# Input-side products of the two recurrence steps of a slot issued together, in alternating PSUM banks, in the last layer of a fused four-layer kernel

### What is the reference?

```python
def step(h, z_t):                                   # _L3_cond_ref, z = x of the layer before
    gate = jax.nn.sigmoid(h @ Wh.T + z_t @ Wz.T + b)
    h_new = jnp.tanh(h * leak + gate * z_t)
    return (h_new, h_new)
...
gate = jax.nn.silu(_bitlinear(x, w_gate))           # _L3_ffn_ref, INNER = 1024
up = _bitlinear(x, w_up)
return _bitlinear(gate * up, w_down)                # _bitlinear rounds its input to 8 bits, row by row
...
x = x + _L3_ffn_ref(_L3_cond_ref(cond_1024, x, ...), ...)
```

### What does the change do?

One `zw_pair(i)` takes the place of the two `zw_product` calls of a slot: it seeds 256 columns of a bank with the bias twice and runs 12 matmuls of 128 columns, for both steps of slot `i`. It is issued behind the second step of the slot before. Even slots accumulate in bank 0, odd ones in bank 1; the columns of a bank are now ordered (output half, step, sequence), so the gate's activation reads two pieces of 64 columns. The turned rounded tile goes to the upper half of the bank that the slot doesn't use, the down product to the upper half of the one it does use; the turn of the rounded tile no longer waits for the gate of the even step. From slot 34 on, the down result is turned into bank 2 in place of bank 3, and the turn of the inner activations after that slot waits for `aqt` in place of `x4`.

```diff
@@ w3_split @@
-bcols = vec[:, B3:B3 + KB].unsqueeze(2).to_broadcast([P, KB, N])
+bcols = vec[:, B3:B3 + KB].unsqueeze(2).to_broadcast([P, KB, 2 * N])
@@ l3_pe @@
+LAST_UP = NT + LAG["F2"]
+def turned_down(d):
+    apart = isinstance(d, int) and d + LAG["F3"] >= LAST_UP
+    return bank[2][:, 0:D] if apart else bank[3][:, 0:D]
-sums = lambda b, s: bank[s][:, b * N:(b + 1) * N]
+sums = lambda b, s, at: bank[at][:, (2 * b + s) * N:(2 * b + s + 1) * N]
-def zw_product(t, s):
+def zw_pair(i, at):
...
-    pe.matmul(bank[s][:, 0:KB * N], identb[:], flat(bias3[0]), start=True, stop=False)
-    pe.matmul(bank[s][:, 0:KB * N], identb[:], flat(bias3[1]), start=False, stop=False)
+    pe.matmul(bank[at][:, 0:2 * KB * N], identb[:], flat(bias3[0]), start=True, stop=False, skip_group_check=True)
+    pe.matmul(bank[at][:, 0:2 * KB * N], identb[:], flat(bias3[1]), start=False, stop=False, skip_group_check=True)
     for w, half in ((wzhi, 0), (wzlo, 0), (wzhi, 1)):
         for b in range(KB):
             for k in range(KB):
-                pe.matmul(sums(b, s), w[:, k, b * P:(b + 1) * P], zsp[:, half, k, bass.ds(t * N, N)], ...)
+                pe.matmul(bank[at][:, 2 * b * N:2 * (b + 1) * N], w[:, k, b * P:(b + 1) * P],
+                          zsp[:, half, k, bass.ds(i * 2 * N, 2 * N)], ...)
...
@@ l3_pe, slot @@
 if live:
-    step(2 * i, 0)
-    zw_product(2 * i + 1, 1)
+    step(2 * i, 0, par)
 if c is not None:
-    if live:
-        pe.wait_ge(sg("tg3"), 2 * i + 1)
     pe.wait_ge(sg("xq"), c + 1)
     for k in range(KB):
-        mm = pe.transpose(bankh[0][:, 2 * P + k * P:2 * P + (k + 1) * P],
+        mm = pe.transpose(bankh[1 - par][:, 4 * P + k * P:4 * P + (k + 1) * P],
...
-    if st["X4"] is not None:
-        pe.wait_ge(sg("x4"), st["X4"] + 1)
+    if not isinstance(i, int) or i <= LAST_UP:
+        if st["X4"] is not None:
+            pe.wait_ge(sg("x4"), st["X4"] + 1)
+    else:
+        pe.wait_ge(sg("aqt"), 2 * a_)
...
 if live:
-    step(2 * i + 1, 1)
+    step(2 * i + 1, 1, par)
 if st["Z"] is not None:
-    if c is not None:
-        pe.wait_ge(sg("xqt"), c + 1)
-    zw_product(2 * i + 2, 0)
+    zw_pair(i + 1, 1 - par)
...
-        mm = pe.matmul(bank[1][:, D:2 * D], aqt[par][:, b, :], wdq[:, b, :], ...)
+        mm = pe.matmul(bank[par][:, D:2 * D], aqt[par][:, b, :], wdq[:, b, :], ...)
...
-    if a_ is not None:
+    if not isinstance(i, int) or i < LAST_UP:
         pe.wait_ge(sg("aqt"), 2 * a_ + 2)
     else:
         pe.wait_ge(sg("x4"), st["X4"] + 1)
     for k in range(KB):
-        mm = pe.transpose(bank[3][:, k * P:(k + 1) * P], ot[par][:, k * P:(k + 1) * P], ident)
+        mm = pe.transpose(turned_down(d)[:, k * P:(k + 1) * P], ot[par][:, k * P:(k + 1) * P], ident)
@@ l3_act, gate @@
-act.activation(tg3.rearrange("p k n -> p (k n)"), bank[s][:, 0:KB * N], ACT.Tanh, scale=ginv)
+act.activation(tg3, bank[par][:, 0:2 * KB * N].rearrange("p (k s n) -> p k s n", k=KB, s=2)[:, :, s], ACT.Tanh, scale=ginv)
```

More of the change, by code:

```diff
@@ L1002, in groups_upto @@
         def groups_upto(t):
-            return t // CT + 1 if t < 12 else NT // 2
+            return t // CT + 1 if t < 14 else NT // 2
         wg = sb("wg", [P, KB, NH])
@@ L1597, in build @@
         ginv = wst[:, 12:13]
-        bias3 = [narrow(F16, area_s, 4096 + 64 * j, 64, KB, N) for j in range(2)]
+        bias3 = [narrow(F16, area_s, 4096 + 128 * j, 128, KB, 2 * N) for j in range(2)]
         wzhi, wzlo = (narrow(F16, area_s, 5632 + 256 * j, 256, KB, D) for j in range(2))
@@ L1728, in from_third @@
             return not isinstance(t, int) or t >= 2
+        LAST_UP = NT + LAG["F2"]
+        def turned_down(d):
+            apart = isinstance(d, int) and d + LAG["F3"] >= LAST_UP
+            return bank[2][:, 0:D] if apart else bank[3][:, 0:D]
         def l3_pe(pe):
-            sums = lambda b, s: bank[s][:, b * N:(b + 1) * N]
-            def zw_product(t, s):
[L1735 to L1738, removed]
+            sums = lambda b, s, at: bank[at][:, (2 * b + s) * N:(2 * b + s + 1) * N]
+            def zw_pair(i, at):
+                if isinstance(i, int):
+                    pe.wait_ge(sg("z_lo"), groups_upto(2 * i))
+                if from_third(i):
+                    pe.wait_ge(sg("tg3"), 2 * i - 2)
                 flat = lambda x: x.rearrange("p k n -> p (k n)")
-                pe.matmul(bank[s][:, 0:KB * N], identb[:], flat(bias3[0]), start=True, stop=False)
-                pe.matmul(bank[s][:, 0:KB * N], identb[:], flat(bias3[1]), start=False, stop=False)
+                pe.matmul(bank[at][:, 0:2 * KB * N], identb[:], flat(bias3[0]), start=True, stop=False, skip_group_check=True)
+                pe.matmul(bank[at][:, 0:2 * KB * N], identb[:], flat(bias3[1]), start=False, stop=False, skip_group_check=True)
                 for w, half in ((wzhi, 0), (wzlo, 0), (wzhi, 1)):
@@ L1744, in zw_product, with step @@
                         for k in range(KB):
-                            pe.matmul(sums(b, s), w[:, k, b * P:(b + 1) * P], zsp[:, half, k, bass.ds(t * N, N)],
-                                      start=False, stop=False)
-            def step(t, s):
+                            pe.matmul(bank[at][:, 2 * b * N:2 * (b + 1) * N], w[:, k, b * P:(b + 1) * P],
+                                      zsp[:, half, k, bass.ds(i * 2 * N, 2 * N)], start=False, stop=False,
+                                      skip_group_check=True)
+            def step(t, s, at):
                 if first(t):
@@ L1752, in step @@
                         for k in range(KB):
-                            mm = pe.matmul(sums(b, s), w3h[:, k, b * P:(b + 1) * P], cond[:, k, :],
-                                           start=False, stop=(b == KB - 1 and k == KB - 1))
+                            mm = pe.matmul(sums(b, s, at), w3h[:, k, b * P:(b + 1) * P], cond[:, k, :],
+                                           start=False, skip_group_check=True, stop=(b == KB - 1 and k == KB - 1))
                     mm.then_inc(sg("g3"), 1)
@@ L1760, in step @@
                         for k in range(KB):
-                            pe.matmul(sums(b, s), w[:, k, b * P:(b + 1) * P], shi3[:, k, :], start=False, stop=False)
+                            pe.matmul(sums(b, s, at), w[:, k, b * P:(b + 1) * P], shi3[:, k, :], start=False, stop=False, skip_group_check=True)
                 pe.wait_ge(sg("s3_lo"), 2 * t)
@@ L1764, in step @@
                     for k in range(KB):
-                        mm = pe.matmul(sums(b, s), w3hi[:, k, b * P:(b + 1) * P], slo3[:, k, :],
-                                       start=False, stop=(b == KB - 1 and k == KB - 1))
+                        mm = pe.matmul(sums(b, s, at), w3hi[:, k, b * P:(b + 1) * P], slo3[:, k, :],
+                                       start=False, skip_group_check=True, stop=(b == KB - 1 and k == KB - 1))
                 mm.then_inc(sg("g3"), 1)
             pe.wait_ge(sg("w3_own"), W3_OWN + KB)
-            zw_product(0, 0)
+            zw_pair(0, 0)
             def gate_up(c, half):
@@ L1832, in slot @@
                     for b in range(IB):
-                        mm = pe.matmul(bank[1][:, D:2 * D], aqt[par][:, b, :], wdq[:, b, :],
+                        mm = pe.matmul(bank[par][:, D:2 * D], aqt[par][:, b, :], wdq[:, b, :],
                                        start=(b == 0), stop=(b == IB - 1))
@@ L1852, in l3_act, with gate @@
             act.wait_ge(sg("w3_own"), W3_OWN + KB)
-            def gate(t, s):
+            def gate(t, par, s):
                 act.wait_ge(sg("g3"), t + 1)
-                act.activation(tg3.rearrange("p k n -> p (k n)"), bank[s][:, 0:KB * N], ACT.Tanh, scale=ginv)\
+                act.activation(tg3, bank[par][:, 0:2 * KB * N].rearrange("p (k s n) -> p k s n", k=KB, s=2)[:, :, s],
+                               ACT.Tanh, scale=ginv)\
                    .then_inc(sg("tg3"), 1)
@@ L1891, in down_scaled @@
                     act.wait_ge(sg("f4_t"), c - 1)
-                act.activation(ot[par], bank[1][:, D:2 * D], ACT.Identity, scale=ko[:, bass.ds(c, 1)])\
+                act.activation(ot[par], bank[par][:, D:2 * D], ACT.Identity, scale=ko[:, bass.ds(c, 1)])\
                    .then_inc(sg("ot"), 1)
@@ L1900, in slot @@
                 if live:
-                    gate(2 * i, 0)
+                    gate(2 * i, par, 0)
                 splits = listed(SPLIT, i, 0)
@@ L1908, in slot @@
                     act.wait_ge(sg("f2_t"), c + 1)
-                    act.activation(xqt.rearrange("p k m -> p (k m)"), bankh[0][:, 2 * P:4 * P], ACT.Identity,
+                    act.activation(xqt.rearrange("p k m -> p (k m)"), bankh[1 - par][:, 4 * P:6 * P], ACT.Identity,
                                    bias=nround).then_inc(sg("xqt"), 1)
@@ L1921, in slot @@
                 if live:
-                    gate(2 * i + 1, 1)
+                    gate(2 * i + 1, par, 1)
                 splits = listed(SPLIT, i, 1)
@@ L1983, in slot @@
```

(2 more changed lines are left out.)

### What did one profiled run look like?

One profiled execution on the slowest core, in us unless ns is written; L12 is line 12 of the kernel. 1 busy time (PEld: TensorE's weight loads), 2 busy tenths in 40 slices (PEclk: granted clock), 3 DMA queues, 4 the chain that ended last, 5 costly groups with the idle time before them and its releaser, 6 DMA issues.

```text
span 942.6 us, 42627 instructions
## 1 busy us (share of the span) xinstructions
PE 835.7 (89%) x17785; PEld 693.5 (74%) x17816; DVE 678.2 (72%) x2097; ACT 618.7 (66%) x1296; POOL 50.1 (5%) x168
## 2 busy tenths in 40 slices
PE   6999659999999999999999888896757699999985
PEld 3444558999999999999999887683645466666663
DVE  2337466777777777777777758646778999999993
ACT  2544645666666656666665545545877799999995
POOL 0000000000000000000000000000001222222220
PEclk9999989999999999999999999997987999999998
DMA  8500000000000000000000004003000000000001
GB/s 331 224 1 0 2 2 3 4 3 0 0 0 0 0 0 0 0 0 0 0 0 2 3 3 179 28 9 130 1 1 2 1 14 22 22 22 22 22 23 34
DMA packets 10492, 26.22 MB, mean 28 GB/s; under 512 B 1072, under 2 KB 7472, under 8 KB 9264
## 3 DMA queue, kind: packets, MB, share of 16 engines
q1 hardware_dynamic: 10416, 25.13, 7.1%
HBM read 20.93 MB, written 4.19 MB: 27 GB/s over the span
## 4 chain that ended last, share of the span: by engine, by line
PE 41%; DVE 28%; ACT 9%; issue 9%; DVEq 1%; DMA 1%; ACTq 0%; SPq 0%
PE bank L626 18%; PE bank L670 7%; PE bank L1779 2%; DVE shi L821 2%; DVE h L818 2%; ACT area_s L708 2%; DVE small L1967 2%; PE bank L1833 2%; ACT tc L715 2%; PE bank L1235 2%; PE bank L1745 1%; DVE area_x L846 1%; DVE area_x L1973 1%; DVE res L863 1%; ACT area_x L729 1%
## 5 line engine op out<-in xcount | busy, mean ns | idle before, releaser
L626 PE MATMUL bank<-shi,area_h 128*128 128x64 f16 x4096 | 198.3, 194 | 8.7 <-DVE shi L821 8.7
L626 PE MATMUL bank<-area_x,area_w 128*128 (+1 forms) x6144 | 201.4, 193 | 4.7 <-issue 3.6
L626 PEld LDWEIGHTS bank<-shi,area_h 128*128 128x128 f16 x4096 | 188.1, 98 | 10.7 <-DVE shi L821 9.6
L626 PEld LDWEIGHTS bank<-area_x,area_w 128*128 128x128 f16 x6144 | 190.6, 98 | 6.0 <-issue 5.6
L708 ACT ACTIVATE area_s<-bank,tiny 128x256 f32<-128x256 f32 x256 | 107.2, 469 | 111.8 <-PE bank L626 110.3
L626 PE MATMUL bank<-slo,area_h 128*128 128x64 f16 x2048 | 137.7, 193 | 0.0
L626 PEld LDWEIGHTS bank<-slo,area_h 128*128 128x128 f16 x2048 | 125.5, 98 | 0.0
L670 PE MATMUL bank<-area_x,area_w 128*128 128x256 f16 x576 | 73.7, 279 | 21.0 <-DVE area_x L846 18.4
L818 DVE SCALAR_TENSOR_TENSOR h<-area_s,tc 128x128 f32 (+1 forms) x128 | 37.3, 291 | 59.2 <-ACT tc L715 59.2
L670 PEld LDWEIGHTS bank<-area_x,area_w 128*128 128x128 f16 x576 | 53.6, 100 | 30.7 <-DVE area_x L846 20.3
L803 DVE SCALAR_TENSOR_TENSOR area_s<-area_s 128x128 f32<-128x128 f32 x128 | 36.8, 288 | 53.3 <-ACT area_s L708 53.3
(11 more groups left out here) (266 smaller groups left out, 1579.9 us busy)
## 6 DMA issues: line engine op xcount, KB each, us to landing
h<-in_xt SPq DMA_DIRECT2D x8, 512.0 KB, 12.2
out_xt<-res SPq DMA_DIRECT2D x16, 256.0 KB, 2.5
area_w<-in_wqkv SPq DMA_DIRECT2D x1, 3072.0 KB, 11.1
area_x<-in_low SPq DMA_DIRECT2D x8, 256.0 KB, 11.6
h<-in_wh SPq DMA_DIRECT2D x2, 1024.0 KB, 14.4
h<-in_wx SPq DMA_DIRECT2D x2, 1024.0 KB, 15.6
area_s<-in_wsm SPq DMA_DIRECT2D x2, 768.0 KB, 8.0
area_h<-in_wo SPq DMA_DIRECT2D x1, 1024.0 KB, 11.1
```

Source lines behind the costliest of these rows:

```text
L626: mm = pe.matmul(gbank(l, s)[:, b * N:(b + 1) * N], w[:, k, b * P:(b + 1) * P], src(k), start=False, skip_group_check=True, stop=(last and ...
```

### How long did it take before?

| | before |
|---|---|
| median of 3 runs | 942.84 us (942.02 to 943.34) |
| the profiled execution | 944.47 us, its span 942.6 us |
| TensorE matmul busy | 835.7 us, 89% of the span |
| VectorE / ScalarE busy | 678.2 us (72%) / 618.7 us (66%) |
| granted TensorE clock, mean over the span | 0.969 |
| chain of waits that ended last, by engine | PE 41%, DVE 28%, ACT 9%, issue 9% |

### What happened to the run time?

The kernel needs nearly the same time, 0.25% more.

The change made the kernel a little slower: 947.01 us (median of 20 runs, 944.12 to 949.24) against 944.21 us (20 runs, 942.02 to 946.86), a ratio of 1.0025 with an interval of 1.0017 to 1.0033, or 2.4 us (1.6 to 3.1); the two medians by themselves differ by 2.8 us. The profiled execution took 945.53 us with a span of 943.7 us.

What follows compares the result with a forecast made beforehand. It took three engines as nearly full, with TensorE's end awaited only in the slot's second half. A 2.7 us loss from the longer input product less 1.2 us gained at the end gave +1.5 us: 944.3 us, range 939.5 to 948.0.

Steps and rivals of the forecast that it cites:

- What leaves the first half becomes idle time: First half of the slot: about 0.6 us of products leave, but TensorE waits for ScalarE's copy anyway, so nothing starts sooner.
- The second half is awaited, and the input product grows by 0.19 us: Second half of the slot: TensorE's work runs back to back; the input product grows from 0.70 to 0.89 us, delaying it.
- Where the loop ends, VectorE's own branch hides it: At a round's end VectorE's late start hides the delay; 11 loop and about 4 unrolled slots lose 2.7 us.
- The stronger rival: All 26 slots with a down product pay 0.19 us: 4.9 less 1.2 us, 946.5 us; slower by over 0.2% given 0.36.
- The end: Behind the last step, the inner activations' turn no longer waits 0.61 us for the addition, in two slots: 1.2 us gained.

### Why was the prediction nearly right, and what it lacked?

The prediction was 944.3 us from 942.84 us, a ratio of 1.0015, with the highest chance (0.42) on a change within 0.2%; measured was 1.0025 (1.0017 to 1.0033), a small loss. Both terms of its sum came out close: 2.7 us of loss forecast for the longer product and some 2.6 us found, 1.2 us of gain forecast at the end and 1.4 us found. But 1.7 us of loss in the loop, from a gap behind its branch, and about 1 us of gain ahead of the loop were not in it. That these two partly cancel in the profiles, so that the total came near, is luck.

**Main cause.** A steady round of the loop, two slots, grew from 12.58 to 12.93 us, and the loop's 11 rounds together from 138.4 to 142.5 us. 0.20 us of the 0.35 us a round is the longer input product in the second half of the slot: with that product issued in the first half, by the same instructions (in a kernel that leaves the input's share out of the gate's sums and serves for the time alone), the round was 12.73 us. 0.15 us is a gap in TensorE's first eight state products behind the loop's branch (0.56 us for 0.40 us): with the loop put back at its old instruction number, 11908 for 11670, by dummy matmuls ahead of the layer, the gap was gone, the round was 12.79 us and the loop took 140.8 us. In that kernel the whole time was level with the kernel before, 944.22 for 944.29 us (ratio 1.0007, 0.9994 to 1.002).

**"What leaves the first half becomes idle time": right in the steady slots.** The change takes input products out of the first half of a slot, and TensorE's idle time ahead of the gate and up products there rose from 0.17 to 0.93 us in the even slot; it waits for ScalarE's copy. Conversely, 0.22 us of extra matmuls put into the first half of the kernel before left its round at 12.57 us.

**"The second half is awaited, and the input product grows by 0.19 us": right in size, incomplete in its reason.** The down product came 0.83 us behind the last state products before, and 1.01 us after. But the 0.70 us that the prediction took for the old product's work was not all work: the down product waited for ScalarE's gate of the odd step. 0.22 us more of matmuls put there in the kernel before cost nothing (round 12.57 us), 0.44 us cost 0.27 us a round. The difference came out right because the wait set the old time and the work sets the new one.

**"Where the loop ends, VectorE's own branch hides it": right, where nothing else was added.** With the gap away the even slot grew by 0.17 us (6.21 to 6.38) and the odd one by 0.03 us (6.37 to 6.40). The forecast had 0.18 and 0, that is 2.0 us for the loop; measured is 140.8 - 138.4 = 2.4 us. In the unrolled slots it had 0.7 us; there the changed kernel lost about 0.2 us. The two together, some 2.6 us, are level with the 2.7 us of the forecast. The stronger rival, that all 26 slots pay 0.19 us, fails on the odd slots, which pay 0.03 us.

**The missing term.** The gap behind the branch, 0.15 us in a steady round and 142.5 - 140.8 = 1.7 us over the loop, is in no row of the kernel before, since it isn't there. It is in ten of the 11 rounds; the first is reached without a branch. It delays the even step's gate, and ScalarE's SiLU, copy and state activation queue up behind that gate. Here the sum fell short: it counted what the products cost, and took it for granted that all that stayed would run as before.

**The end, 1.2 us gained because the turn of the inner activations no longer waits for the addition: right.** That turn now runs right behind the down result's turn. The last two long intervals between additions went from 5.02 and 4.19 us to 4.26 and 3.57 us; that is 1.4 us where 1.2 us was forecast. Both profiles have the low clock in these two. In the run with the loop at its old place, at full clock there, they took 4.01 and 2.60 us. In the kernel before with 0.44 us of extra matmuls in the second half of its slots the first of them was at full clock too and took 4.78 us, 0.77 us more than 4.01, as 5.02 is 0.76 us more than 4.26: the clock does not make this gain.

**The beginning: not in the forecast, and for the most part not the change.** From the first state activation to the first addition it took 51.91 us before and 50.96 us after, 0.95 us less. Most of it is in the second slot (10.05 to 8.77 us). In the profile of the kernel before, this slot ran at a granted clock of 0.50, the 1.2 GHz level, until 717.5 us, and TensorE's turns kept VectorE waiting 1.26 us; in that of the changed kernel they did not. It would be easy to credit the input product that is gone from the first half. But the kernel before with 0.44 us of extra matmuls from slot 8 on, which is unchanged up to there, took 51.18 us in all and 9.16 us for the second slot, with a wait of 0.37 us, in a profile whose low clock lay in other places. So 0.73 of the 0.95 us appeared there without the change, and whether the other 0.22 us belongs to it is open. The amount of low clock does not explain it: between those two points it was about 10 us in both profiles of unchanged code and about 14 us after. What differs is where it falls; this is read from single profiles and was not tried alone.

In the two profiles the last layer thus adds up to -0.95 (beginning) + 4.15 (loop) + 0.2 (slots beside it) - 1.4 (end) = +2.0 us. Of the 4.15 us, 3.85 are 11 x 0.35; the rest lies in the second round, where the gap is 0.24 us and not 0.16 us, and in the last one. The first round, which has no gap, grew by only 0.21 us.

### What carries over to other kernels?

Before counting longer work as a delay, find what its successor waits for: the time between two instructions of an in-order queue is the larger of the work and the wait, and the room between them can be measured by adding matmuls until the period moves (here nothing at 0.22 us, 0.27 us a round at 0.44 us). Fewer matmul instructions bring nothing where they are taken out of a stretch that waits anyway, and joining two calls moves the work of both to the place of one. When a loop's period changes by a tenth of a microsecond more than the work explains, compare the first instructions behind the branch: their gap can depend on where the loop lies in the program, and an edit ahead of it can shift it in or out. And before a gain in a stretch with a low clock is credited to an edit, look for a run with the same code in that stretch and the low clock elsewhere.

### What did the runs show of the hardware that was not expected?

The first state products behind a loop's branch took 0.40 us with the loop at instruction 11908 and 0.56 to 0.59 us in steady rounds with the loop at 11670 (counting TensorE's instructions in the program, two for each matmul), in the same order and shapes. In the changed kernel three weight loads run up to 852.23, and the other five start from 852.33 on, as do six of the eight matmuls:

```profile
852.09 0.14 PEld L1768 LDWEIGHTS bank<-area_x,area_s 128*128 128x128 f16 x3 [0.29 <-DVE area_x L1967]
852.33 0.21 PEld L1768 LDWEIGHTS bank<-area_x,area_s 128*128 128x128 f16 x5
```

```profile
852.33 0.34 PE L1768 MATMUL bank<-area_x,area_s 128*128 128x64 f16 x6
```

So the gap lies behind the third load and the second product. In the first pass through the loop, reached without a branch, the eight took 0.40 us. That the place decides between these two is shown, and a shorter loop does not by itself make the gap: at 11908 the loop of the changed kernel, with 303 instructions for 366, has none. What makes the gap, the fetching of instructions or another thing, is open. The Trainium skill, "Runtime: NRT & Kernel Launch", Instruction fetch mechanics, says that a taken branch to a page outside the two held ones costs a fetch, in pages of 256 instructions; the loops of 366 instructions from 11908 and of 303 from 11670 or 11908 each lie over two pages by that count, so this rule alone does not tell them apart.
